# Down projection in rounded parts, causal mask as a select, x times step on ScalarE, with a new stage order

## The chip, the core and the metric

One core of one Trainium2 chip runs the whole program in one launch. The metric is the device time in microseconds (us), the median of several runs. One execution is also recorded by the profiler, and its records are what is read below. TensorE does the matrix products, VectorE (DVE in the records), ScalarE (ACT) and GpSimd (POOL) the elementwise work, SyncE (SP) issues the transfers.

## What is computed

16 sequences of 1024 tokens with 256 features. Each token is normalised; the result goes through a Mamba2 layer (4 heads of 128, state of 64) and, beside it, through a gated feed-forward layer (704 hidden features) whose inputs and weights are rounded to blocks of FP4. Both results are added to the input:

```python
x = L0_attn_u
xn = _layernorm(x, axis=-1)
x = x + attn(xn, ...) + ffn(xn, w_gate, w_up, w_down)

# attn, cut to what matters
zxbcdt = einsum('bld,od->blo', layernorm(u), l2norm(in_proj_w)) * DIM ** -0.5
x, B, C = silu(conv4(xBC)); dt = softplus(dt_raw + dt_bias)
decay = where(tri, exp(cum_i - cum_j), 0)
y = (C B^T * decay * dt) x + C exp(cum) state + D x
g = y * silu(z);  g = g * rsqrt(mean(g^2) + eps) * rms_w
out = einsum('bld,od->blo', g, l2norm(out_proj_w))

# ffn
h = silu(fp4(xn) @ fp4(w_gate)^T) * (fp4(xn) @ fp4(w_up)^T)
out = fp4(h) @ fp4(w_down)^T
```

The step dt multiplies x here (the operand xdt) rather than the scores. The triangle `tri` is the causal mask.

## The kernel before

The tokens are worked off in blocks of 512, two to a sequence and 32 in all, each of 4 tiles of 128 tokens. After a setup that turns and rounds the weights, every engine runs its own queue over the 32 blocks. The body of that queue is an order written out by hand in the code (function `body` under each engine) and holds the scan, the feed-forward and the output of this block mixed with the projection, convolution, step and first tile (tile 0) of the next one, whose names have `nxt` in the code. An engine takes its queue strictly in order; what holds it back are waits on semaphores. The eight PSUM banks are handed out by a list of `job` lines: a name may be written to its bank only after the last reader of the name before it in that bank.

Where precision is needed, TensorE works with two parts in a rounded 32-bit type (F32R in the code; the profile prints f32 for it on TensorE): a high part and the rest, and three products hi x hi, hi x lo, lo x hi (`thrice`). `in_proj` and `ffn_up` do so. The others work in plain float32, the down projection (line 759) and the out projection (line 768) among them.

The feed-forward goes like this for each tile t, each step by a queue of its own:

- `ffn_up` (TensorE, line 651) fills three banks, 512 + 512 + 384 columns: gate, up, and both their rests; `gates` (ScalarE, line 901) is the silu of 512 and of 192 columns, the second from the third bank.
- `h_make` (VectorE, lines 1514 to 1524) multiplies, takes the peak of each block of 16, a sixth of it, the reciprocal, and scales that by JUST_BELOW; `h_over_scale` (GpSimd, 1190), `h_round` (ScalarE, 977), `h_to_grid` (VectorE, 1528 and 1531), `h_times_scale` (GpSimd, 1195) round to FP4.
- `h_turn` (TensorE, 749) transposes into the banks ht(t,0) and ht(t,1), `h_turned` (ScalarE, 995) copies them to `ht` in three pieces.
- `output` (TensorE) is the down product with `wdown_t` (six pieces of k), the sum of squares (764), and the out projection; `rms` (VectorE, 1578), `rms_root` (GpSimd, 1199) and `output` (VectorE, 1587 and 1590) end it.

The scan: `steps` (TensorE, 663 and 665), `steps_in`, `steps_out`, `steps_end` (VectorE, 1448 to 1475) with `softplus` and `softplus_log` (ScalarE) give dt. `running_sums` and `log_decays` (TensorE, 675 to 697) give the sums; line 689 writes seg, line 691 adds a large negative number above the diagonal with a product of the identity and `never_r`, and line 697 gives cum. `decays` (ScalarE, 957) are four exponentials of 128 columns a tile and `carries` (965) two of 512 a block. `convolved`, `other_taps` (VectorE, 1503) and `silu_x` (ScalarE, 937) are the convolution. `scan_in` (TensorE, 707 to 713) transposes x and forms the scores, and waits for all five silu_x of the block. `scan_operands` (VectorE, 1540 and 1546) makes xdt and bw, `attend` (GpSimd, 1221 and 1225) att and ce, `scan_out` (TensorE, 724 to 737) y; `with_skip`, `carry_on` (VectorE), `gated`, `add_squares`, `keep` (GpSimd) and `square` (ScalarE, 982) follow.

ScalarE evaluates its functions with tables. Silu needs another table than Exp, and a load (ACT_TABLE_LOAD in the records, put in by the compiler) stands ahead of the first use after the other. The end of ScalarE's body, with the next block's tile 0 in it, is

```python
                    gates(nxt, 0)
                    silu_x(nxt, other, (4,))
                h_turned(at, 3)
                square(at, 3)
                if more:
                    carries(nxt, 0)
                    decays(nxt, 0)
```

and that of TensorE's is ffn_up(nxt, 0), h_turn(at, 3), log_decays(nxt, 0), scan_in(nxt, 0), log_decays(nxt, 1), output(at, 3).

## Time and profile before

| | us |
|---|---|
| median of three runs | 2380.61 (2378.88 to 2384.29) |
| the profiled execution | 2381.41 |
| its span, first to last instruction | 2379.7 |
| TensorE busy | 2280.0 (96%) |
| VectorE busy | 1937.7 (81%) |
| ScalarE busy | 1418.7 (60%) |
| GpSimd busy | 1382.4 (58%) |

The page divides the span into 40 slices. TensorE is idle in the first, busy six tenths of the second, and at nine tenths or more in all that follow but the last; its granted clock is at nine tenths or more except in the second slice. A record of a matmul is longer than what it holds the engine up, since matmuls overlap: the chain of waits, which counts from the start of one to the start of the next, is the better measure of what a product costs. A table load is 1283 ns each time.

### The profile page before, as it was taken

Reading aid. Unit: us, or ns where it says so; the run is one execution under the profiler, and the core shown is the slowest. Engines: PE = TensorE matmul, PEld = TensorE weight load, DVE = VectorE, ACT = ScalarE, POOL = GpSimd, SP = SyncE. Lnnn points to the kernel's source line nnn. Section 1 sums busy time; section 2 is a strip of 40 time slices with the busy share of each in tenths; the row PEclk is TensorE's granted clock in tenths of the full one; section 3 lists DMA queues with packets and bytes.
Section 4 is the critical chain, followed back from the end, with each engine's and each line's share of the span. In section 5 each row is a group of like instructions: output and inputs, shape, how many; then the busy total and the mean of one; then the engine's idle time right before and its main releaser. Section 6 shows DMA issues by size and latency. Waiting matters only on the chain.

```text
span 2379.7 us, 44220 instructions
## 1 busy us (share of the span) xinstructions
PE 2280.0 (96%) x13378; PEld 1887.0 (79%) x13378; DVE 1937.7 (81%) x3769; ACT 1418.7 (60%) x2948; POOL 1382.4 (58%) x1289
## 2 busy tenths in 40 slices
PE   0699999999999999999999999999999999999998
PEld 0588888888888888888888888888888888888886
DVE  7678888887888888788888888888788888878884
ACT  2556666656666656666656666656666665666662
POOL 5056565565655566655666655565655656665554
PEclk9899999999999999999999999999999999999999
DMA  3000110010110010111001011001011001011000
GB/s 101 16 17 28 35 34 26 17 34 28 34 35 27 18 32 28 35 34 35 17 25 35 28 35 34 26 17 35 29 34 35 25 17 35 28 35 34 25 16 10
DMA packets 63896, 70.91 MB, mean 30 GB/s; under 512 B 4844, under 2 KB 56816, under 8 KB 63600
## 3 DMA queue, kind: packets, MB, share of 16 engines
q1 hardware_dynamic: 61560, 66.80, 9.5%
q8 instruction: 140, 2.29, 0.4%
q14 instruction: 156, 1.28, 0.2%
q10 hardware_dynamic: 2040, 0.54, 0.1%
HBM read 37.97 MB, written 16.78 MB: 23 GB/s over the span
## 4 chain that ended last, share of the span: by engine, by line
PE 72%; DVE 8%; issue 8%; POOL 7%; ACT 4%; DMA 0%; SPq 0%; DVEq 0%; ACTq 0%; POOLq 0%
PE bank L651 16%; PE bank L641 13%; PE bank L759 12%; PE bank L768 8%; PE bank L737 4%; PE bank L749 3%; PE bank L724 2%; PE bank L732 2%; PE bank L707 2%; POOL hv L1195 2%; POOL hv L1190 2%; PE bank L628 1%; PE bank L764 1%; PE bank L697 1%; PE bank L689 1%
## 5 line engine op out<-in xcount | busy, mean ns | idle before, releaser
L759 PE MATMUL bank<-wdown_t,ht 128*128 128x256 f32 (+1 forms) x1536 | 384.7, 392 | 4.0 <-ACT ht L995 1.9
L1503 DVE SCALAR_TENSOR_TENSOR xcs<-xraw,cw,xcs 128x512 f32<-128x512 f32 x480 | 368.6, 806 | 3.8 <-ACT xcs L930 2.8
L1199 POOL TENSOR_TENSOR rg<-rq,minus_half 128x1 f32<-128x1 f32 x128 | 97.9, 765 | 443.3 <-DVE rq L1578 443.3
L759 PEld LDWEIGHTS bank<-wdown_t,ht 128*128 128x128 f32 (+1 forms) x1536 | 271.8, 190 | 81.2 <-issue 49.2
L651 PE MATMUL bank<-wgu_hi,xqt_hi 128*128 128x512 f32 (+1 forms) x768 | 299.5, 390 | 2.2 <-DVE less_sum L1488 1.2
L651 PE MATMUL bank<-wgu_lo,xqt_hi 128*128 128x512 f32 (+1 forms) x768 | 287.2, 374 | 0.0
L651 PE MATMUL bank<-wgu_hi,xqt_lo 128*128 128x512 f32 (+1 forms) x768 | 286.9, 374 | 0.0
L1190 POOL TENSOR_TENSOR hv<-hv,hrs 128x704 f32<-128x704 f32 x128 | 177.7, 1388 | 148.4 <-DVE hrs L1524 144.5
L641 PE MATMUL bank<-u2t_hi,win_hi 128*128 128x512 f32 x576 | 246.2, 427 | 14.2 <-ACT arena L957 7.7
L768 PE MATMUL bank<-wout_t,g 128*128 128x256 f32 x1024 | 252.6, 389 | 0.0
L977 ACT ACTIVATE he<-hv 128x704 bf16<-128x704 f32 x128 | 102.4, 800 | 243.6 <-POOL hv L1190 243.6
L1195 POOL TENSOR_TENSOR hv<-hv,hs 128x704 f32<-128x704 f32 x128 | 195.7, 1529 | 57.8 <-DVE hv L1531 57.8
L641 PE MATMUL bank<-u2t_lo,win_hi 128*128 128x512 f32 x576 | 229.2, 398 | 0.0
L641 PE MATMUL bank<-u2t_hi,win_lo 128*128 128x512 f32 x576 | 227.7, 395 | 0.0
L1206 POOL TENSOR_TENSOR g<-g,arena 128x512 f32<-128x512 f32 x128 | 170.1, 1329 | 72.1 <-DVE g L1559 72.1
L1514 DVE TENSOR_TENSOR hv<-sg,bank 128x512 f32<-128x512 f32 (+1 forms) x256 | 127.4, 518 | 102.4 <-ACT sg L901 69.1
L901 ACT ACTIVATE sg<-bank 128x512 f32<-128x512 f32 (+1 forms) x256 | 118.8, 464 | 143.4 <-PE bank L651 142.7
L1221 POOL TENSOR_TENSOR att<-arena,scm 128x512 f32<-128x512 f32 x128 | 164.0, 1281 | 68.5 <-ACT scm L972 68.5
L1528 DVE SCALAR_TENSOR_TENSOR hv<-he,hv 128x704 f32<-128x704 bf16 x128 | 114.0, 890 | 108.6 <-ACT he L977 108.6
L768 PEld LDWEIGHTS bank<-wout_t,g 128*128 128x128 f32 x1024 | 184.8, 190 | 19.8
L1211 POOL TENSOR_TENSOR gsq<-gsq 128x256 f32<-128x256 f32 x128 | 109.4, 855 | 125.1 <-ACT gsq L982 124.1
L937 ACT ACTIVATE xcs<-xcs 128x512 f32<-128x512 f32 x160 | 100.7, 630 | 111.1 <-DVE xcs L1503 110.2
(192 smaller groups left out, 5706.1 us busy)
## 6 DMA issues: line engine op xcount, KB each, us to landing
u_norm<-in_L_attn_u SPq DMA_DIRECT2D x32, 512.0 KB, 3.6
u_in<-in_L_attn_u SPq DMA_DIRECT2D x32, 512.0 KB, 3.5
out<-u_in SPq DMA_DIRECT2D x32, 512.0 KB, 3.0
arena<-xcs SPq DMA_DIRECT2D x96, 128.0 KB, 2.4
arena<-in_L_attn_in_proj_w SPq DMA_DIRECT2D x1, 1152.0 KB
hv<-in_L_ffn_w_down SPq DMA_DIRECT2D x1, 704.0 KB, 9.7
arena<-in_L_ffn_w_gate SPq DMA_DIRECT2D x1, 640.0 KB, 8.4
arena<-in_L_ffn_w_up SPq DMA_DIRECT2D x1, 640.0 KB, 9.9
```

The lines of the kernel that those rows point to most:

```text
L641: mm = nc.tensor.matmul(banks[b][:, :], wt[:, k, col:col + P], x[:, k, :], start=(n == 0), stop=(n == 3 * KT - 1))
L651: mm = nc.tensor.matmul(banks[b][:, 0:c1 - c0], x[:, k, t * P:(t + 1) * P], wt[:, k, c0:c1], start=(n == 0), stop=(n == 3 * KT - 1))
L759: nc.tensor.matmul(banks[b][:, DIM:2 * DIM], ht[0:w, t % 2, k, :], wdown_t[0:w, k, :], start=(k == 0), stop=(k == FT - 1))
L768: mm = nc.tensor.matmul(banks[b][:, 0:DIM], g[:, t % 2, m], wout_t[:, m, :], start=(m == 0), stop=(m == ZT - 1))
L901: act.activation(sg[:, c0:c1], banks[b][:, 0:c1 - c0], ACT.Silu).then_inc(sg_done.sem, 1)
L1190: pool.tensor_tensor(v, v, spread(hrs[:, t % 2], HB), ALU.mult).then_inc(hv_done.sem, 1)
L1195: pool.tensor_tensor(v, v, spread(hs[:, t % 2], HB), ALU.mult).then_inc(hq_done.sem, 1)
L1206: pool.tensor_tensor(g[:, t % 2], g[:, t % 2], zs[:, :, t * P:(t + 1) * P], ALU.mult).then_inc(g_done.sem, 1)
L1221: pool.tensor_tensor(att[:, t % 2], decay[:, t], scm[:, t % 2].unsqueeze(1).broadcast_to((P, HEADS, P)), ALU.mult).then_inc(att_done.sem, 1)
L1503: dve.scalar_tensor_tensor(out=xc[h][:, m, :], in0=xraw[:, m, j:j + BLOCK], scalar=cw[:, m, j:j + 1], in1=xc[h][:, m, :], op0=ALU.mult, op ...
L1514: dve.tensor_tensor(hv[:, t % 2, c0:c1], sg[:, c0:c1], banks[b][:, from_:from_ + c1 - c0], ALU.mult).then_inc(h_done.sem, 1)
L1528: dve.scalar_tensor_tensor(out=hv[:, t % 2], in0=he[:, :], scalar=FLOOR, in1=hv[:, t % 2], op0=ALU.max, op1=ALU.add).then_inc(htm_done.sem, 1)
```

## The change

Down projection. Its operand ht and its weights are split in a high and a low part, and three products of the rounded type take the place of one in float32. ScalarE's copy writes the high part, and a new VectorE step, `h_rest`, subtracts it from the bank for the low part; the bank is free after that.

Mask. Line 691 goes, with its constants. GpSimd, after the product that makes att, sets what lies above the diagonal to zero with `affine_select`, in place, as an instruction of its own with a wait between.

x times step. ScalarE makes xdt with four scaled copies of 128 columns (`x_steps`) in place of one VectorE product. The scaling by JUST_BELOW moves from VectorE to GpSimd.

Order. The bodies of all four engines and the bank list are written anew. The descriptor scratch of the program is set to 4096 bytes.

```diff
-        wdown_t = sb("wdown_t", [P, FT, DIM])
+        wdown = [sb("wdown_hi", [P, FT, DIM], F32R), sb("wdown_lo", [P, FT, DIM], F32R)]
...
-        ht = sb("ht", [P, 2, FT, P])
+        ht = [sb("ht_hi", [P, 2, FT, P], F32R), sb("ht_lo", [P, 2, FT, P], F32R)]
...
+        job(6, "q", 0, of_next=True)
...
+        job(6, "ht", 2, 0)
...
+        job(5, "ht", 3, 0)
...
+        job(5, "cum", 1, of_next=True)
...
                     nc.tensor.matmul(banks[b][:, :], tile_row[:, t], sums[:, :, :].rearrange("k h i -> k (h i)"),
-                                     start=True, stop=False)
-                    nc.tensor.matmul(banks[b][:, :], ident_r[:, :], never_r[:, :].unsqueeze(1).broadcast_to((P, HEADS, P)),
-                                     start=False, stop=True).then_inc(bank.filled_sem[b], 1)
+                                     start=True, stop=True).then_inc(bank.filled_sem[b], 1)
...
-                    nc.tensor.matmul(banks[b][:, DIM:2 * DIM], ht[0:w, t % 2, k, :], wdown_t[0:w, k, :],
-                                     start=(k == 0), stop=(k == FT - 1))
+                    for n, (h_, w_) in enumerate(((0, 0), (1, 0), (0, 1))):
+                        nc.tensor.matmul(banks[b][:, DIM:2 * DIM], ht[h_][0:w, t % 2, k, :], wdown[w_][0:w, k, :],
+                                         start=(k == 0 and n == 0), stop=(k == FT - 1 and n == 2))
...
+            def x_steps(at, h, t):
+                b = bank.of("xtok", t)
+                act.wait_ge(*dt_done.at(at))
+                act.wait_ge(*bank.filled(at, "xtok", t))
+                place, last = two_before(at, t)
+                act.wait_ge(*bank.filled(place, "y", last, 1))
+                for m in range(HEADS):
+                    ins = act.activation(xdt[:, t % 2, m], banks[b][:, m * P:(m + 1) * P], ACT.Copy, scale=dts[:, h, t, m:m + 1])
+                ins.then_inc(xdt_done.sem, 1)
...
+                pool.tensor_scalar(hrs[:, t % 2], hrs[:, t % 2], JUST_BELOW, None, ALU.mult).then_inc(hscale_done.sem, 1)
...
-                                   ALU.mult).then_inc(att_done.sem, 1)
+                                   ALU.mult).then_inc(product_done.sem, 1)
+                pool.wait_ge(*product_done.at(at, t))
+                pool.sem_inc(waited, 1)
+                pool.affine_select(out=att[:, t % 2], in_=att[:, t % 2], compare_op=ALU.is_ge, fill=0.0, base=0,
+                                   pattern=[[0, HEADS], [1, P]], channel_multiplier=-1).then_inc(att_done.sem, 1)
...
+            def h_rest(at, t):
+                for part_, k0, k1, rows in ((0, 0, 4, P), (1, 4, FT - 1, P), (1, FT - 1, FT, FR)):
+                    b = bank.of("ht", t, part_)
+                    dve.wait_ge(*ht_hi_done.at(at, 2 * t + part_))
+                    c0 = (k0 - 4 * part_) * P
+                    ins = dve.tensor_tensor(ht[1][0:rows, t % 2, k0:k1].rearrange("p k i -> p (k i)"),
+                                            banks[b][0:rows, c0:c0 + (k1 - k0) * P],
+                                            ht[0][0:rows, t % 2, k0:k1].rearrange("p k i -> p (k i)").bitcast(F32),
+                                            ALU.subtract)
+                    if k1 != FT - 1:
+                        ins.then_inc(ht_done.sem, 1)
```

The later half of the new orders (`at` is this block, `nxt` the next), as the code reads after the change:

```
TensorE  steps(nxt) scan_in(3) ffn_up(3) scan_out(2) in_proj x 1,2,3(nxt) output(1) turn q(nxt)
         running_sums(nxt) h_turn(2) scan_out(3) output(2) ffn_up(nxt,0) log_decays(nxt,0)
         h_turn(3) scan_in(nxt,0) log_decays(nxt,1) output(3)
ScalarE  gates(3) x_steps(3) square(1) softplus softplus_log score_out(3) convolved 2,3 h_round(3)
         convolved 4 silu_x 0 turned q silu_x 1 sums_high h_turned(2) square(2) silu_x 2 silu_x 3
         square(3) gates(nxt,0) decays(nxt,0) silu_x 4 decays(nxt,1) h_turned(3) carries(nxt,0)
         h_round(nxt,0) decays(nxt,2) carries(nxt,1) score_out(nxt,0) skips decays(nxt,3) x_steps(nxt,0)
GpSimd   x_times_scale(nxt) h_times_scale(2) add_squares(1) h_over_scale(3) rms_root(1) attend(3)
         gated(2) add_squares(2) rms_root(2) gated(3) keep(3) h_times_scale(3) h_over_scale(nxt,0)
         add_squares(3) rms_root(3)
VectorE  h_to_grid(2) steps_in tap x_to_grid h_rest(1) h_make(3) with_skip(2) carry_on(2) tap
         steps_out scan_operands(3) steps_end 3 taps h_to_grid(3) rms(1) tap rest q output(1)
         h_rest(2) 2 taps with_skip(3) 5 taps rms(2) tap sums_low output(2) tap carry_on(3)
         h_make(nxt,0) h_rest(3) h_to_grid(nxt,0) rms(3) output(3) scan_operands(nxt,0)
```

## Rows read from the trace of the kernel before

**Rows 1.** The page, part 1: busy time, share of the span, instructions.
```profile
PE 2280.0 (96%) x13378; PEld 1887.0 (79%) x13378; DVE 1937.7 (81%) x3769; ACT 1418.7 (60%) x2948; POOL 1382.4 (58%) x1289
```

**Rows 2.** TensorE's waits: total us, times, longest us.
```profile
PE bank L611 <- DVEq L1392: 64.8, 1, 64.8
PE bank L641 <- ACT arena L957: 7.7, 1, 7.7
```

**Rows 3.** Chain of waits, three stretches: start us, us, what.
```profile
120.33 2.92 PE bank L641 x6
...
1082.64 2.79 PE bank L759 x12
...
1100.67 3.81 PE bank L651 x18
1104.49 0.66 PE bank L749 x6
...
1105.38 0.23 PE bank L691
...
1106.07 0.47 PE bank L697 x4
...
1108.74 3.02 PE bank L759 x12
...
2316.34 1.40 PE bank L641 x6
```

**Rows 4.** Groups by line and form, TensorE: count, busy us, mean ns, idle.
```profile
L759 PE MATMUL bank<-wdown_t,ht 128*128 128x256 f32 x1280 | 304.5, 385 | 4.0 <-ACT ht L995 1.9
...
L697 PE MATMUL bank<-sums,own_cols 128*128 128x256 f32 x256 | 40.7, 281 | 0.3 <-DVE hv L1514 0.3
```

**Rows 5.** VectorE in order of time: start us, us, what, idle before.
```profile
1070.82 0.17 DVE L1448 TENSOR_TENSOR dtr<-bank,dtb_bc 128x16 f32<-128x16 f32 x1
...
1071.23 0.92 DVE L1453 SCALAR_TENSOR_TENSOR dtn<-dtr 128x16 f32<-128x16 f32 x1
...
1089.93 0.15 DVE L1578 TENSOR_SCALAR rq<-bank 128x1 f32<-128x1 f32 x1
...
1092.36 1.29 DVE L1439 TENSOR_TENSOR xqt_lo<-bank,xqt_hi 128x512 fp32r<-128x512 f32 x2
```

**Rows 6.** ScalarE in order of time, end of one block.
```profile
1104.52 0.33 ACT L901 ACTIVATE sg<-bank 128x192 f32<-128x192 f32 x1 [1.82 <-PE bank L651]
1104.75 0.62 ACT L937 ACTIVATE xcs<-xcs 128x512 f32<-128x512 f32 x1
1105.27 0.90 ACT L995 ACTIVATE ht<-bank 128x512 f32<-128x512 f32 x3
...
1106.70 1.28 ACT L965 ACT_TABLE_LOAD   x1
...
1108.49 1.13 ACT L957 ACTIVATE arena<-bank,less_sum 128x128 f32<-128x128 f32 x4
1109.49 0.62 ACT L965 ACTIVATE arena<-bank 128x512 f32<-128x512 f32 x1
```

**Rows 7.** Groups by line and form, GpSimd.
```profile
L1221 POOL TENSOR_TENSOR att<-arena,scm 128x512 f32<-128x512 f32 x128 | 164.0, 1281 | 68.5 <-ACT scm L972 68.5
...
L1123 POOL TENSOR_SCALAR_AFFINE_SELECT gsq<-gsq 36x512 f32<-36x512 f32 x1 | 0.6, 628 | 0.0
```

**Rows 8.** Stretches before the loop: us, busy (count) by engine, PEclk, DMA, GB/s.
```profile
core 0: us, PE busy (x) PEld busy (x) DVE busy (x) ACT busy (x) POOL busy (x), PEclk, DMA share, GB/s
104.00:108.00 4.00, 2.30 (x10) 1.43 (x9) 3.38 (x6) 2.48 (x5) 0.00 (x0) 1.00 0.43 131
108.00:111.00 3.00, 2.90 (x13) 2.80 (x14) 1.74 (x5) 1.69 (x2) 1.04 (x1) 0.55 0.00 0
```

**Rows 9.** TensorE in order of time, end of the span.
```profile
2366.65 0.87 PE L749 MATMUL bank<-ident,hv 128*128 128x128 f32 x6 [1.62 <-POOL hv L1195]
2368.31 4.52 PE L759 MATMUL bank<-wdown_t,ht 128*128 128x256 f32 x12 [0.79 <-ACT ht L995]
```

More of the change, by code:

```diff
@@ L324, in build @@
-        job(2, "cum", 0, of_next=True)
-        job(5, "xtok", 0, of_next=True)
+        job(4, "ff", 2, 1)
+        job(7, "ff", 2, 2)
+        job(6, "u", 0, of_next=True)
+        job(1, "u", 1, of_next=True)
+        job(3, "xtok", 2)
+        job(0, "score", 2)
+        job(5, "out", 0)
+        job(2, "sumsq", 0)
+        job(3, "y", 1, 0)
+        job(4, "y", 1, 1)
+        job(6, "x", 4, of_next=True)
+        job(1, "x", 0, of_next=True)
+        job(0, "ht", 1, 0)
+        job(5, "ht", 1, 1)
@@ new lines, in build @@
+        job(3, "dt", of_next=True)
+        job(7, "xtok", 3)
+        job(4, "score", 3)
+        job(6, "ff", 3, 0)
+        job(3, "ff", 3, 1)
+        job(1, "ff", 3, 2)
+        job(0, "y", 2, 0)
+        job(5, "y", 2, 1)
+        job(7, "x", 1, of_next=True)
+        job(6, "x", 2, of_next=True)
+        job(3, "x", 3, of_next=True)
+        job(2, "out", 1)
+        job(1, "sumsq", 1)
+        job(6, "q", 0, of_next=True)
+        job(5, "q", 1, of_next=True)
+        job(3, "sums", of_next=True)
@@ new lines, in build @@
+        job(1, "back", of_next=True)
+        job(6, "ht", 2, 0)
+        job(4, "ht", 2, 1)
+        job(0, "y", 3, 0)
+        job(7, "y", 3, 1)
+        job(2, "out", 2)
+        job(4, "sumsq", 2)
+        job(5, "ff", 0, 0, of_next=True)
+        job(7, "ff", 0, 1, of_next=True)
+        job(6, "ff", 0, 2, of_next=True)
+        job(3, "seg", 0, of_next=True)
+        job(2, "seg", 1, of_next=True)
+        job(0, "cum", 0, of_next=True)
+        job(5, "ht", 3, 0)
+        job(3, "ht", 3, 1)
@@ L1022, in _ @@
             convolved(start, 0, (4,))
+            silu_x(start, 0, (0,))
             turned(start, "q", xqt[0], xqt_hi_done, None)
-            silu_x(start, 0, (0,))
+            silu_x(start, 0, (1,))
             sums_high(start)
-            silu_x(start, 0, (1,))
             silu_x(start, 0, (2,))
@@ L1044, in body @@
                 score_out(at, 1)
+                if more:
+                    halo(nxt, other)
                 gates(at, 1)
+                h_turned(at, 0)
+                x_steps(at, h, 1)
                 z_gates(at, (0, 1, 2))
-                h_turned(at, 0)
+                h_round(at, 1)
                 z_gates(at, (3,))
-                h_round(at, 1)
                 if more:
                     norm_again(nxt)
+                square(at, 0)
                 gates(at, 2)
                 score_out(at, 2)
-                square(at, 0)
+                x_steps(at, h, 2)
                 if more:
-                    halo(nxt, other)
                     turned(nxt, "u", u2t[0], u2t_hi_done, bank.filled(at, "z", ZT - 1))
@@ L1059, in body @@
                 if more:
-                    softplus(nxt)
-                    convolved(nxt, other, (0,))
-                    x_round(nxt)
-                square(at, 1)
-                h_turned(at, 1)
-                if more:
-                    convolved(nxt, other, (1,))
+                    convolved(nxt, other, (0,))
+                    convolved(nxt, other, (1,))
+                    x_round(nxt)
+                h_turned(at, 1)
+                gates(at, 3)
+                x_steps(at, h, 3)
+                square(at, 1)
+                if more:
+                    softplus(nxt)
                     softplus_log(nxt)
-                gates(at, 3)
                 score_out(at, 3)
-                h_round(at, 3)
                 if more:
@@ L1611, in _ @@
             other_taps(start, 0, (3,), (2,))
+            sums_low(start)
             other_taps(start, 0, (4,), (2,))
@@ L1656, in body @@
                     other_taps(nxt, other, (1,), (0,))
+                    steps_out(nxt)
+                scan_operands(at, h, 3)
+                if more:
+                    steps_end(nxt, other)
                     other_taps(nxt, other, (0,), (1,))
                     other_taps(nxt, other, (1,), (1,))
+                    other_taps(nxt, other, (0,), (2,))
                 h_to_grid(at, 3)
@@ L1682, in body @@
                     other_taps(nxt, other, (4,), (2,))
+                carry_on(at, h, 3)
+                if more:
                     h_make(nxt, 0)
-                carry_on(at, h, 3)
+                h_rest(at, 3)
                 if more:
```

244 lines of the change are left out of this document (97 added, 147 removed).

## The prediction

> **What bounds the kernel now.** I read the page first, then TensorE's waits, then the chain of waits through one block, then ScalarE in order of time. By the page TensorE is busy 96% of the span [rows 1]. By its waits, nearly all of the rest is one wait of 64.8 us in the setup and one of 7.7 us ahead of the loop [rows 2]; every other is under 2 us in total. So in the loop nothing but TensorE's own queue counts. The first block starts at 120.33 and the last at 2316.34 [rows 3], with 31 periods between: 70.84 us for one. 63.4 us follow, and 1.7 us lie outside the span of the profiled execution (2381.41 us in all, 0.8 above the median of the three runs, which is within their spread). The sum below is made against 2381.4.
>
> **What the change takes from TensorE.** Pitches, not record lengths, are what counts, and the chain gives them. A float32 down product costs two instructions for each of its six pieces: 1280 records of the full form for 128 tiles of five such pieces [rows 4], the sixth being half as deep. The 12 take 2.79 to 3.02 us [rows 3], 11.6 us in a block (two products near the one end, two near the other). The new one is 18 instructions of 256 columns in the rounded type. Rows of just that form exist: the cum products of line 697, one record each [rows 4], four in 0.47 us [rows 3], 0.1175 each, with a fresh weight load each time. 18 x 0.1175 = 2.12 us for a tile, 8.5 for a block: 3.1 less. At worst the weight loads don't overlap in a run of 18 and all is lost again; four in a row show no sign of it. The mask product (line 691) is 0.23 us [rows 3] four times: 0.92 less. With TensorE alone a block is 70.84 - 3.1 - 0.9 = 66.8 us.
>
> **What it adds elsewhere, by load.** VectorE gets a subtraction of 704 columns a tile, about 1.25 us (two of 128x512 take 1.29, [rows 5], so 0.65 for the first part, at most as much for the two small ones), and loses the x times step product and a small scale step, together about 1.1: no change. ScalarE gets four 128x128 copies a tile with a scale, by the exponentials of that shape 1.00 us from one group to the next [rows 6]: +4 us a block. GpSimd gets the select of 512 columns, 0.63 us by the select with as many columns (over fewer partitions) at the setup, at most the 1.28 of the product over the same tile [rows 7], and the small scale step. By load alone nobody overtakes 66.8 us. By order somebody does.
>
> **The moved steps: the end of ScalarE's block.** Before, this queue holds gates(0), silu_x(4), h_turned(3), square(3), then one table load and the exponentials. In [rows 6] it can be seen: gate at 1104.52, silu at 1104.75, the ht copies at 1105.27, table load at 1106.70. The operand of tile 3's down product is there when TensorE arrives. After the change the queue is gates(0), decays(0), silu_x(4), decays(1), h_turned(3). Silu and Exp alternate, and each alternation loads a table: 1.28 us, and the next activation starts 1.30 after the load does [rows 6]. scan_in(0) waits for silu_x(4), output(3) for h_turned(3) and then VectorE's new h_rest(3). From the end of ffn_up(0), all in sequence: second gate 0.37; load 1.30; four exponentials 1.13; load 1.30; silu 0.62; load 1.30; exponentials to the next group 1.00; first ht copy 0.60 (as the silu of that shape); h_rest 1.25 and handing over 0.07. That is 8.9 us [rows 5, 6]. Beside it TensorE has from the end of ffn_up (1104.48) to output(3) (1108.74) 4.26 us, less 0.92 for the mask: 3.3 us [rows 3]. It waits 5.6 us in every block, whatever the rest does. Bank 5 holds the same line: cum(1) needs it from ht(3,0), so log_decays(1) can't fill the gap. Block: 66.8 + 5.6 = 72.4, already over 70.84.
>
> By the Trainium skill (ScalarE: Activation LUTs, What ACT_TABLE_LOAD costs) a switch of sets costs the load of about 1283 ns and some 1380 ns of drain, and its rule is to batch calls by set, which speaks against this order. The row agrees on the load and shows 0.02 us where the drain would be.
>
> **Stalls further up the block.** attend(3) now stands behind h_over_scale(3) and rms_root(1), and rms_root(1) behind VectorE's rms(1). VectorE's stretch from the first operation on dt to rms(1) is 19.1 us before (1070.82 to 1089.93, [rows 5]); in the new order the step h_to_grid(2) and the product leave it and one tap and h_rest(1) enter. Port contention moves it too: a 16-column operation takes 0.92 us there [rows 5]. I put it at 15 to 19. Root, product, select and ce on GpSimd come after, 3.4 us. TensorE has about 18 us between the end of steps and the ce products of scan_out(3), by pitches as in [rows 3]. That is a stall of 0 to 4 us. The q transposes' bank 6, which h_turn(2) takes over after rest q, and h_rest(2) ahead of output(2) end at about the same time, so they don't add. Another 0.7 us or so comes from square(3), now ahead of gates(0): it waits for gated(3), which waits on GpSimd for rms_root(2), which waits for rms(2) behind seven taps of VectorE. Below nothing neither can go. I take 2.0 for both, the middle of the bounds: 74.4.
>
> **The clock.** A TensorE that stands still for about 6 of 9 us in each block may lose its clock. At the start 2.30 us of work in 4 came ahead of a stretch with a granted clock of 0.55, that is the lower level, 1.2 GHz, for most of it [rows 8]. At the end the last down product, after two waits of 1.62 and 0.79 us, takes 4.52 us [rows 9] where 3.02 is usual [rows 3]. So 1.5 us a block, between 0 and 2.2: 75.9.
>
> **Outside the loop.** Before the loop two more table loads (2.6) and four scaled copies (1.0) stand against a shorter TensorE part; down weights are now moved twice, by both engines (about 1), and x work ahead of steps: +2.2, between -1 and +5. The tail loses 3 us of down and gains h_rest and the select on its chains: +0.6, between -3 and +3. The smaller descriptor scratch and the SyncE queue, whose c moves now wait for attend(3) at the latest and still end well ahead of scan_in(0), cost nothing. **Sum:** 120.3 + 2.2 + 31 x 75.9 + 64.0 + 1.7 = 2541 us.
>
> **The rivals.**
> - *The same queue with less on top* (clock holds, or no stalls upstream): 72.4 to 75 us a block, 2430 to 2510. For it: the clock stayed 1.00 in a 4 us stretch at the start with 2.30 us of work [rows 8]. Chance 0.27.
> - *VectorE is late as well.* The select holds GpSimd longer and VectorE's small operations wait for it, as the 0.92 us row does [rows 5]; the stretch reaches its upper bound and so does the clock: 77 us and more, 2575 up. Chance 0.11. By the Trainium skill (SBUF — State Buffer, SBUF: two separate sides) VectorE and GpSimd share a pair of ports under an exclusive lock; a length of 0.92 us for 16 columns agrees with that.
> - *TensorE stays the bound, the other side.* If the 8.9 us from the end of ffn_up(0) to output(3) were under 3.3, nothing would show: 66.8 us a block, 2381.4 - 32 x 4.0 + 2.2 = 2256. It decides at 3.3 + 4.0 = 7.3 us: with a shorter chain the block is under 70.84. Against it: in-order engines and three loads that the silu and exponential rows force. Chance 0.06.
> - *The reloads don't happen* (one table serves both): the chain is 3.9 shorter, TensorE's gap too short for the clock to fall, 70.5 us, 2374: too near to no change to say more. Against it: silu, and then a load ahead of the exponentials, stand in the same queue before [rows 6]. Chance 0.03.
> - *A switch in the middle of full work costs more than the one seen.* The load of [rows 6] came where ScalarE had little behind it. If each of the three took twice 1.28, a block would be 3.8 us longer, 79.7: 2660. Against it: the 0.02 us behind the load. Chance 0.03. The Trainium skill's figure for a switch, named above, is of this size.
>
> **How the numbers follow.** The forecast, 75 to 77 us a block, has 0.50. Slower holds 0.50 + 0.27 + 0.11 + 0.03 = 0.91; the case without reloads splits; the TensorE-bound case is faster: faster 0.07, same 0.02. Within 0.2% is about what a measurement of this kernel can't tell from no change. The range goes from the floor (72.4, less 0.4 should the products run some five per cent quicker, with the lower ends outside the loop: 2420) to 78 us a block (2605), and leaves out the last three rivals and a part of the second.
>
> **What would show it.** In the new profile: down products at about 0.118 us pitch, 18 to a tile; six table loads a block in place of four, two between silu and exp near its end; waits of TensorE for ScalarE's xcs (line of silu_x) and for VectorE's ht_lo, about 3 us each, once a block; granted clock under 1 in the stretch with output(3); the period 75.9. The prediction fails if the waits are there but short, or if the period is near 67 (then a load or a queue position is read wrongly), or if the 256-column products take over 0.15 us.

## The result and the profile after

The changed kernel takes 2780.3 us (2779.7 to 2781.0), the kernel before beside it 2379.9: a ratio of 1.169, interval 1.167 to 1.170. The forecast was 2541 us within 2420 to 2605. The direction was right; the size was outside the range, 239 us above the forecast.

The page after, part 1 and the clock row of part 2, which answer to [rows 1]:

```profile
PE 2392.4 (86%) x14018; PEld 2013.8 (72%) x14018; DVE 1967.5 (71%) x3898; ACT 1647.8 (59%) x3527; POOL 1612.4 (58%) x1543
...
PEclk9889989899998989989899998989989899998999
```

TensorE falls from 96% to 86% of the span, yet it is busy 112 us longer although its work in the loop became less, and the clock row has an 8 in 13 of its 40 slices, where the kernel before has only nines behind the setup. Two losses, then: it waits, and it runs slower when it works. Its waits, as in [rows 2] (line waited at, last releaser, total, times, longest):

```profile
PE bank L762 <- POOL gsq L1229: 95.0, 31, 3.1
PE bank L610 <- DVEq L1412: 64.2, 1, 64.2
PE bank L704 <- ACT xcs L935: 52.7, 32, 3.8
PE bank L746 <- ACT arena L955: 46.8, 31, 1.7
PE bank L694 <- DVE ht_lo L1555: 45.4, 31, 2.1
PE bank L746 <- DVE xqt_lo L1457: 28.1, 31, 1.1
PE bank L640 <- DVE hv L1532: 16.0, 14, 1.2
...
PE bank L746 <- DVE bw L1570: 4.7, 12, 0.8
```

Without the setup's 64.2 these are 288.7 us, 9.3 for each of the 31 periods ("a block" from here on). In the names of the code: L762 is the sum of squares, L704 scan_in, L746 h_turn, L694 the cum product of log_decays(1), L640 in_proj. L704, L694 and the first L746 row lie in the forecast queue at the end of the block: 144.9, or 4.7 a block. The other four are further up: 143.8, or 4.6 a block. The largest of all, 3.1 us at the sum of squares of tile 2, was on no list of mine.

The chain of waits through the second half of one block (start, us, what):

```profile
1006.38 1.28 POOL att L1237
...
1012.89 3.63 POOL gsq L1229
...
1016.56 0.59 PE bank L762 x2
1017.15 3.62 PE bank L766 x8
1020.77 4.69 PE bank L650 x18
...
1033.19 0.70 DVE ht_lo L1555
...
1033.93 1.23 PE bank L694 x4
1035.16 4.14 PE bank L757 x18
1039.30 0.51 PE bank L762 x2
1039.81 3.46 PE bank L766 x8
```

The chain comes by attend(3), as forecast, but ends in an add (L1229) that took 3.63 us. Two pieces of the same view, from another place, where TensorE had been at work before:

```profile
1061.82 2.31 PE bank L757 x18
...
1064.45 1.83 PE bank L766 x8
```

The same instructions take two lengths. The output projection (L766 x8) takes 3.62 and 3.46 us behind the two stalls and 1.83 elsewhere; the down product (L757 x18) 4.14 against 2.31. ffn_up (L650 x18) takes 4.69 against 3.81, the cum products (L694) 1.23 against 0.47 [rows 3], and the sum of squares (L762 x2) 0.59 and 0.51 against 0.31. The view by stretches says why; its columns are those of [rows 8], the clock is the third number from the end:

```profile
1010.00:1017.00 7.00, 3.91 (x30) 3.57 (x29) 6.18 (x12) 1.35 (x3) 5.69 (x3) 0.91 0.25 56
1017.00:1021.00 4.00, 4.00 (x11) 3.19 (x12) 1.90 (x5) 1.26 (x2) 3.58 (x4) 0.50 0.00 0
...
1026.00:1034.00 8.00, 3.93 (x20) 2.71 (x18) 2.52 (x7) 7.93 (x17) 2.85 (x4) 0.71 0.00 1
1034.00:1039.60 5.60, 5.60 (x24) 5.15 (x24) 2.05 (x4) 5.60 (x16) 0.00 (x0) 0.50 0.00 0
```

From 1017 to 1021 and from 1034 to 1039.6 TensorE is busy all the time at 0.50, the lower level (1.2 GHz). Of the 7 us ahead of the first it had worked 3.91, of the 8 ahead of the second 3.93. The excess of the listed pieces over their fast lengths is 1.79 + 0.88 + 0.28 at the first place and 0.76 + 1.83 + 0.20 + 1.63 at the second: 7.4 us in this block.

Not every block loses as much. In the one before it ffn_up is almost at its fast length again:

```profile
934.23 3.35 PE bank L766 x8
937.58 3.85 PE bank L650 x18
```

and the output projection at that block's end takes 1.97 by its record. The blocks go by turns: the mean granted clock is 0.93 from 875 to 958.5 us and 0.88 from 958.5 to 1042. TensorE's busy time in the loop, weighted by what the granted clock lacked, gives 5.5 and 7.6 us by turns, 6.5 us a block over the 31. This weighting makes the loss of the kernel before 0.1 us a block.

The books of one block: the first one starts at 120.32, the last at 2710.87, so the period is 83.57. Less 9.3 of waits and 6.5 of clock, 67.8 is left, where the prediction had 66.8 for TensorE alone. So the clock and the waits further up have to be explained first, and then 1.0 us of TensorE's own.

Why the sum of squares waits. VectorE in order of time, and GpSimd in the same stretch:

```profile
1012.80 3.38 DVE L1521 SCALAR_TENSOR_TENSOR xcs<-xraw,cw,xcs 128x512 f32<-128x512 f32 x5
```

```profile
1012.89 3.62 POOL L1229 TENSOR_TENSOR gsq<-gsq 128x128 f32<-128x128 f32 x1
```

A GpSimd add of 128 columns takes 3.62 us. It begins 0.09 us after VectorE's run of five taps and ends 0.33 after the run does (1012.80 + 3.38 = 1016.18). (A tap is one product-and-add of the convolution, 128x512, with two inputs in SBUF.) The first theory: an instruction of GpSimd that reads SBUF is held off while VectorE runs instructions with two inputs in SBUF, and not for one of them but for the whole unbroken run.

### The profile page after: what moved, and what is told of

It is laid out like the page before. It is cut to its first block, busy times and chain, and to the rows that moved or that the text cites. A ratio compares the mean times of both kernels' runs of the same rounds, so it can differ in the third digit from the quotient of the medians.

```text
span 2778.0 us, 46943 instructions
## 1 busy us (share of the span) xinstructions
PE 2392.4 (86%) x14018; PEld 2013.8 (72%) x14018; DVE 1967.5 (71%) x3898; ACT 1647.8 (59%) x3527; POOL 1612.4 (58%) x1543
## 3 DMA queue, kind: packets, MB, share of 16 engines
q8 instruction: 141, 2.31, 0.4%
## 4 chain that ended last, share of the span: by engine, by line
PE 46%; POOL 21%; issue 17%; DVE 8%; ACT 6%; SPq 0%; DMA 0%; POOLq 0%; ACTq 0%; DVEq 0%
PE bank L650 12%; PE bank L640 8%; PE bank L766 8%; PE bank L757 5%; POOL gsq L1229 5%; POOL gsq L1227 3%; POOL hv L1206 3%; PE bank L734 3%; POOL hv L1211 2%; POOL xv L1164 2%; POOL att L1237 2%; ACT L955 2%; POOL g L1222 1%; DVE xv L1363 1%; DVE xv L1366 1%
## 5 line engine op out<-in xcount | busy, mean ns | idle before, releaser
L1521 DVE SCALAR_TENSOR_TENSOR xcs<-xraw,cw,xcs 128x512 f32<-128x512 f32 x480 | 339.5, 744 | 0.5 <-issue 0.3
L766 PE MATMUL bank<-wout_t,g 128*128 128x256 f32 x1024 | 327.9, 476 | 0.0
L650 PE MATMUL bank<-wgu_hi,xqt_hi 128*128 128x512 f32 (+1 forms) x768 | 309.6, 403 | 2.4 <-DVE xqt_lo L1457 2.4
L650 PE MATMUL bank<-wgu_lo,xqt_hi 128*128 128x512 f32 (+1 forms) x768 | 292.7, 381 | 0.0
L650 PE MATMUL bank<-wgu_hi,xqt_lo 128*128 128x512 f32 (+1 forms) x768 | 291.4, 379 | 0.0
L1555 DVE TENSOR_TENSOR ht_lo<-bank,ht_hi 128x512 fp32r<-128x512 f32 (+2 forms) x384 | 135.7, 409 | 184.7 <-ACT ht_hi L1003 184.7
L766 PEld LDWEIGHTS bank<-wout_t,g 128*128 128x128 f32 x1024 | 235.8, 242 | 37.2
L757 PE MATMUL bank<-wdown_hi,ht_hi 128*128 128x256 f32 (+1 forms) x768 | 259.9, 338 | 1.6 <-DVE ht_lo L1555 1.6
L640 PE MATMUL bank<-u2t_hi,win_hi 128*128 128x512 f32 x576 | 240.4, 417 | 17.6 <-DVE hv L1532 16.0
L757 PE MATMUL bank<-wdown_hi,ht_lo 128*128 128x256 f32 (+1 forms) x768 | 238.7, 311 | 0.0
L757 PE MATMUL bank<-wdown_lo,ht_hi 128*128 128x256 f32 (+1 forms) x768 | 238.5, 311 | 0.0
L640 PE MATMUL bank<-u2t_lo,win_hi 128*128 128x512 f32 x576 | 229.1, 398 | 0.0
L640 PE MATMUL bank<-u2t_hi,win_lo 128*128 128x512 f32 x576 | 227.6, 395 | 0.0
L1203 POOL TENSOR_SCALAR hrs<-hrs 128x44 f32<-128x44 f32 x128 | 42.4, 331 | 270.7 <-DVE hrs L1540 270.7
L757 PEld LDWEIGHTS bank<-wdown_hi,ht_hi 128*128 128x128 f32 (+1 forms) x768 | 168.9, 220 | 22.9 <-issue 7.2
L746 PE MATMUL bank<-ident,hv 128*128 128x128 f32 (+1 forms) x768 | 113.3, 277 | 83.3 <-ACT arena L955 46.8
```

The source lines that it names most:

```text
L640: mm = nc.tensor.matmul(banks[b][:, :], wt[:, k, col:col + P], x[:, k, :], start=(n == 0), stop=(n == 3 * KT - 1))
L650: mm = nc.tensor.matmul(banks[b][:, 0:c1 - c0], x[:, k, t * P:(t + 1) * P], wt[:, k, c0:c1], start=(n == 0), stop=(n == 3 * KT - 1))
L746: mm = nc.tensor.transpose(banks[b][0:w, q * P:(q + 1) * P], hv[:, t % 2, k * P:k * P + w], ident[:, :])
L757: nc.tensor.matmul(banks[b][:, DIM:2 * DIM], ht[h_][0:w, t % 2, k, :], wdown[w_][0:w, k, :], start=(k == 0 and n == 0), stop=(k == FT - 1 ...
L766: mm = nc.tensor.matmul(banks[b][:, 0:DIM], g[:, t % 2, m], wout_t[:, m, :], start=(m == 0), stop=(m == ZT - 1))
L1521: dve.scalar_tensor_tensor(out=xc[h][:, m, :], in0=xraw[:, m, j:j + BLOCK], scalar=cw[:, m, j:j + 1], in1=xc[h][:, m, :], op0=ALU.mult, op ...
```

## The experiments

**1 to 3: the two stalls, each alone and both.** The first kernel puts ScalarE's end of block back to one switch of tables ahead of h_turned(3) (`after` is the changed kernel):

```diff
                     gates(nxt, 0)
-                    decays(nxt, 0)
                     silu_x(nxt, other, (4,))
-                    decays(nxt, 1)
+                    decays(nxt, 0)
                 h_turned(at, 3)
                 if more:
+                    decays(nxt, 1)
                     carries(nxt, 0)
```

> The changed kernel with the end of ScalarE's body put as gates(0), silu_x(4), decays(0), h_turned(3), decays(1): one load between silu and exp where there were three, and h_turned(3) ahead of decays(1). Theory (the stalls at the block's end are this queue, and the clock falls because TensorE stands still there and at the sum of squares): the waits for ScalarE's silu (1.65 us a block) and for the low part of ht (1.46) go, the one for decays(0) (1.5) stays within 1 us, the wait at the sum of squares (3.06) stays; the clock loss of output(3), about 3.7 us, goes at least in part. Period 83.6 less 3 to 7: total 2560 to 2690. Rival (the period is set by the chain through GpSimd and VectorE further up, and TensorE only waits elsewhere instead): 2740 to 2780.

The second makes VectorE wait, ahead of the five taps, for GpSimd's adds of tile 2:

```diff
                 with_skip(at, 3)
                 if more:
+                    dve.wait_ge(*gsum_done.at(at, 2))
+                    dve.sem_inc(waited, 1)
                     other_taps(nxt, other, (4,), (0,))
```

> The changed kernel with one wait more: VectorE waits for GpSimd's sum of squares of tile 2 before its run of five convolution taps. Theory (GpSimd's two adds take 1.70 and 3.63 us in that place because VectorE's unbroken run of taps keeps it from the shared port, and TensorE's 3.06 us at the sum of squares follow from that): the adds take 0.7 to 1.7 and 0.5 us, VectorE is held up 0.5 to 1 us, TensorE's wait falls under 0.7 us a block and with it the clock loss in the out projection of tile 2 and ffn_up(0), about 2.7 us; period less 3 to 6, total 2590 to 2690. Rival (the adds are long for another reason, or the chain before them, attend(3) behind rms_root(1), sets the time): the adds stay long or TensorE's wait stays over 2 us, total 2750 or more.

The third has both edits.

> Both edits together. Theory: waits of TensorE under 4 us a block in all, the clock hardly falls (mean over 0.97), period 70 to 73: total 2370 to 2460. If the clock loss comes from anything else than the standing still (the new mix of products, say), waits shrink but the mean clock stays under 0.94 and the total over 2520.

Measured, each run once, the kernel before at 2379.4 on that chip: 2615.4, 2625.1 and 2468.3 us, mean granted clock 0.945, 0.932 and 0.979 (0.908 in the changed kernel). Kernels of this document that ran several times spread by 0.4% at most, so gains of this size need no second run. The first two lie in their expected ranges; the third is 8 us above its own, with the clock where it was expected. The gains over 2780.3 are 165 and 155 us, and both together give 312: they add almost exactly (320), so the two stalls are separate. The waits of the first kernel:

```profile
PE bank L746 <- ACT arena L955: 62.8, 31, 2.0
```

Scan_in's wait (52.7) shrinks to one of 3.8 us ahead of the loop and the wait for ht_lo leaves the list; the one for the exponentials at h_turn grows from 46.8 to 62.8. Net the waits fall by some 78 us, half of what the time falls; the other half is clock (by the weighting above 4.0 us a block where it was 6.5). Here is the end of a block in the first kernel's chain; the output projection is fast again, the down product (2.85) only in part:

```profile
976.50 2.85 PE bank L757 x18
...
979.66 1.83 PE bank L766 x8
```

In the second kernel the group of the 128-column adds is:

```profile
L1229 POOL TENSOR_TENSOR gsq<-gsq 128x128 f32<-128x128 f32 x128 | 58.8, 459 | 10.0
```

0.459 us on average, where the changed kernel has 1.226, and the wait of 95.0 is gone. VectorE was not made faster, only kept from starting; TensorE gets its sum of squares 3 us sooner a block, and 5.0 us a block are won. That is more than the stall, by the clock again (4.1 us a block lost to it in place of 6.5).

**4: the clock by itself.** Products on data that is there in any case, whose result is overwritten, keep TensorE at work in the two stalls. Nothing else is given an earlier place; only the wait for the bank moves ahead of them:

```diff
+                if t == 2:
+                    for n in range(12):
+                        nc.tensor.matmul(banks[b][:, 0:512], wgu_hi[:, 0, 0:P], wgu_hi[:, 0, 0:512], start=True, stop=True)
                 pe.wait_ge(*gsum_done.at(at, t))
```

and six of them likewise in scan_in(0), ahead of its wait for ScalarE.

> The changed kernel with products that nothing reads, put where TensorE stands still: 12 of 512 columns ahead of the wait for the sum of squares of tile 2, 6 ahead of scan_in(0). They write a bank that is overwritten afterwards, so the output is untouched. Theory (the clock falls because TensorE stands still): the chains stay, the granted clock rises from 0.908 to over 0.97, the out projection of tiles 2 and 3 goes back from 3.5 us to about 1.85 and the down product of tile 3 from 4.1 to 2.3; the period loses 4 to 7 us: total 2560 to 2660. Rival (the clock falls by a total of work or by the mix): the clock stays at or under 0.91 and the total at 2780 or more.

Measured, run once: 2651.0 us with a granted clock of 0.980, 129 us (4.2 a block) below the changed kernel for 18 additional products a block. The adds of GpSimd are as late as before (1228 ns on average). The chain of that kernel, from the late add on:

```profile
974.12 1.83 PE bank L772 x8
975.95 3.84 PE bank L650 x18
...
989.01 3.35 PE bank L760 x18
...
992.88 3.62 PE bank L772 x8
```

At the first place all is back at full clock (1.83, 3.84). At the second the six products weren't enough in this block: the wait for ht_lo (68.9 us, 31 times) still leaves TensorE idle, and the output projection behind it takes 3.62. Over the loop the clock costs 1.3 us a block here, and nothing in 13 of the 31. So it is idleness that costs the clock, not the kind of work, and the clock alone, with every stall as it was, is worth at least 4.2 us a block.

**5 to 8: the parts without the new order.** The same edits laid into the order and banks of the kernel before: all three parts, the down product with h_rest alone, the mask alone, and x_steps with GpSimd's small scale step alone.

```diff
                 if more:
                     other_taps(nxt, other, (0,), (0,))
+                h_rest(at, 1)
                 h_make(at, 3)
```

(h_rest(0) likewise ahead of with_skip(0), h_rest(2) ahead of with_skip(3), h_rest(3) behind h_make(nxt, 0); x_steps(0) and x_steps(3) stand behind score_out of their tile, x_steps(1) behind gates(1), x_steps(2) ahead of h_round(2).)

> All parts of the change (three products and h_rest, the select, x times step on ScalarE, the small scale step on GpSimd) in the order and the bank list of the kernel before, with h_rest and x_steps put where that order leaves room. Theory (the parts are a gain for TensorE, the new order is what costs): TensorE's queue falls from 70.8 to about 67.6 us a block (a tile's down product measured at 2.31 us in the changed kernel, not 2.12), h_rest ahead of output(2) and output(3) stalls it about 1.3: 68.9, clock at 0.99, total 2300 to 2350. Rival (the parts themselves, by GpSimd's select, ScalarE's copies and the port that VectorE and GpSimd share, make the chains too long in any order): waits of over 5 us a block, clock under 0.96, total over 2450.

> The kernel before with the down projection as three products alone, h_rest on VectorE on top of its other work. Theory: 2.3 us less on TensorE a block, 1.0 to 2.0 back as waits for the low part of ht: total 2330 to 2375. Rival (VectorE becomes the bound with 5 us more): over 2420.

> The kernel before with the mask as GpSimd's select alone. Theory: 0.92 us less on TensorE a block and nothing late: total 2345 to 2360. Rival (the select of 0.64 us and the wait in it make ce or the sums of squares late): 2385 or more.

> The kernel before with x times step as four ScalarE copies and the small scale step on GpSimd, nothing else. TensorE's queue is the same. Theory: within 0.5% of the kernel before, 2370 to 2392. Rival (ScalarE's 4 us more a block make a gate or an ht copy late): 2400 or more.

| parts in the old order | us | ratio to before, interval | clock |
|---|---|---|---|
| all three | 2452.2 | 1.0301 (1.0284 to 1.0319) | 0.987 |
| down product | 2519.8 | 1.0589 (1.0568 to 1.0610) | 0.975 |
| mask | 2382.5 | 1.0011 (1.0001 to 1.0021) | 0.995 |
| x times step | 2400.5 | 1.0088 (1.0067 to 1.0108) | 0.992 |

So of the 400 us of the change some 328 are its order (2780.3 - 2452.2), and 72 remain with the order undone. My theory had wanted all three at or under 2350, and fell; its rival (over 2450) had the time, though not its signs, as the clock is 0.987 where it had wanted under 0.96. Alone, none pays: the down product lands in its rival's range (over 2420), the x times step at the edge of its rival's (2400 or more), the mask between its two. The smaller descriptor scratch of the change is no part of this: a later kernel that has it, and otherwise only fills that nobody reads, takes what the kernel before takes (2381.2, below). The down product shows why. Its TensorE waits:

```profile
PE bank L761 <- DVE g L1573: 58.0, 32, 3.2
PE bank L652 <- DVE ht_lo L1541: 48.6, 32, 1.7
PE bank L713 <- DVE ht_lo L1541: 24.0, 31, 0.9
```

VectorE is busy 2077.1 us in it, 139 more than before [rows 1], for the subtraction, and the banks of ht are free only when it has been done. TensorE, whose work became less, now waits for VectorE at three places. With the x times step taken from VectorE as well (and the mask; VectorE 1920.3 with all three) the time falls by 68 us, though that part alone costs 21. The parts pay for one another, but not enough. With the x times step alone VectorE is busy 1766.9 us, 171 less than before, and TensorE waits more all the same, at in_proj: 20.4 us for VectorE's hv and 13.6 for ScalarE's exponentials, where it waited 0.4 and 7.7 before. The mask alone takes 21.1 us from TensorE's busy time (2258.9 against 2280.0), 0.66 a block where I had reckoned 0.92. As much comes back as waits, most of it for ScalarE's carries behind their table load:

```profile
PE bank L755 <- ACT arena L961: 15.1, 31, 0.5
```

The other is 5.5 us in 31 times, for VectorE's state at L693.

**9: an order of my own for all three.** ScalarE as in the first kernel with carries(0) ahead of the exponentials, h_make(1) and carry_on(3) sooner on VectorE, the banks of ht, out and some neighbours exchanged, and attend(3) and add_squares in front of the small roots on GpSimd, of which this is the core:

```diff
-                rms_root(at, 1)
                 attend(at, 3)
+                keep(at, h, 3)
+                rms_root(at, 1)
                 gated(at, 2)
                 add_squares(at, 2)
-                rms_root(at, 2)
                 gated(at, 3)
...
+                add_squares(at, 3)
+                rms_root(at, 2)
```

> All parts of the change, and its order with the places mended that held TensorE: h_turned(3) ahead of the first table load and carries(0), its bank (ht(3,1)) no longer behind seg(0); the q copies ahead of silu_x(0); attend(3) and keep(3) ahead of rms_root(1), gated(3) ahead of rms_root(2), square(2) and square(3) earlier, carry_on(3) right after with_skip(3); ten bank numbers changed to suit. Theory (the parts gain for TensorE and only the order costs): the end of the block stalls about 1.1 us in place of 4.6, the sum of squares none, bank 6 and cum(0) under 0.5 each, the clock stays over 0.985; period 69 to 71: total 2330 to 2390. Rival (the parts make chains that no order can hide): waits of TensorE over 3 us a block, total over 2430.

Measured: 2503.7 us, ratio 1.0519 (1.0502 to 1.0537), clock 0.979. A miss (2330 to 2390 was expected), and worse than the third kernel (2468.3) and than the parts in the old order (2452.2). None of TensorE's larger waits in the loop is for ScalarE now; VectorE is late instead (busy 2042.2 against 1967.5). The rows show it paying at the same run of five taps; VectorE, then GpSimd:

```profile
997.26 6.12 DVE L1521 SCALAR_TENSOR_TENSOR xcs<-xraw,cw,xcs 128x512 f32<-128x512 f32 x5
```

```profile
998.31 1.83 POOL L1211 TENSOR_TENSOR hv<-hv,hs 128x704 f32<-128x704 f32 x1
...
1001.37 0.79 POOL L1229 TENSOR_TENSOR gsq<-gsq 128x128 f32<-128x128 f32 x1
```

Here GpSimd gets its turns, and the five taps take 6.12 us in place of 3.38. In the changed kernel it was the other way about. So a long run of taps doesn't always shut GpSimd out: in the kernel before, too, the same add for tile 2 stands beside a run of taps and takes 0.78 us.

**10: the one part that can pay.** The mask alone, and carries(0) ahead of square(3) on ScalarE, which is the wait that the mask had run into:

```diff
                 h_turned(at, 3)
-                square(at, 3)
                 if more:
                     carries(nxt, 0)
+                square(at, 3)
+                if more:
                     decays(nxt, 0)
```

> The mask alone as GpSimd's select in the order of before, as already run, and on ScalarE carries(0) ahead of square(3). In the run without that, TensorE's 0.92 us a block came back as waits, most of it for carries(0), whose table load stands behind h_turned(3) and square(3) and whose bank output(3) needs. Theory (the order of before has a chain just behind TensorE's queue, so that a saving there turns into a wait): the wait for carries(0), 0.49 us a block, goes and the total falls by 10 to 20 us, to 2362 to 2372. Rival (something else comes due at the same time): no more than 5 us less, 2377 to 2384.

Measured: 2373.6 us (2370.7 to 2374.5) against 2378.6, ratio 0.9978 (0.9968 to 0.9987). It beats both kernels, by 0.2% only, and falls between the two ranges expected (2362 to 2372, and 2377 to 2384). TensorE's busy time is 2255.3, 24.7 us less than before; of that 5 arrive. The wait for carries is gone from the list, and a part has moved on to in_proj (L639 <- issue, 13.4 us in 14 times).

**11 and 12: what VectorE and GpSimd do to each other.** Both are the kernel before with more work for GpSimd behind the adds of squares of tile 2, which nobody reads: three products of 128x512, or eight fills of 128x512 bf16 without an input.

```diff
                 add_squares(at, 2)
+                for n in range(3):
+                    pool.tensor_tensor(spare_out[:, n], spare[:, :], spare[:, :], ALU.mult)
                 rms_root(at, 2)
```

```diff
                 add_squares(at, 2)
+                for n in range(8):
+                    pool.memset(spare_out[:, n], 1.0)
                 rms_root(at, 2)
```

> The kernel before, plus, on GpSimd in every block behind the adds of squares of tile 2, three products of 128x512 fp32 from one spare tile of SBUF into another that nobody reads. GpSimd idles some 3.7 us about there, and three such products take 3 x 1.28 = 3.8 us by the rows. The theory that the port that VectorE and GpSimd share is nearly as loaded as TensorE (about 64 of 73 us a block are GpSimd's two-input instructions and VectorE's of two SBUF inputs) has the load rise to 68: VectorE's taps and h_to_grid become longer, TensorE gets new waits for VectorE, and the time goes to 2400 to 2460. The rival, that GpSimd's own queue is what matters, gives this kernel the same time as the next one. If neither counts, 2380 to 2385.

> The kernel before, plus, at the same place of GpSimd's queue, eight fills with a constant (128x512 bf16, no input), which should hold GpSimd for about as long as the three products of the other kernel, 3 to 4.2 us. The theory of the shared port: no instruction of VectorE becomes longer through them, and the time stays at 2378 to 2395. The rival, that GpSimd's queue is what matters whatever it does in it: the same time as with the three products, within 5 us.

Measured: 2419.3 us with the products, ratio 1.0166 (1.0149 to 1.0183), and 2381.2 us with the fills, ratio 1.0008 (0.9998 to 1.0018). In one block with the products, GpSimd and VectorE:

```profile
1110.60 4.38 POOL L1277 TENSOR_TENSOR spare_out<-spare 128x512 f32<-128x512 f32 x3
1115.92 0.99 POOL L1202 TENSOR_TENSOR rg<-rq,minus_half 128x1 f32<-128x1 f32 x1 [0.95 <-DVE rq L1583]
```

```profile
1109.36 4.71 DVE L1508 SCALAR_TENSOR_TENSOR xcs<-xraw,cw,xcs 128x512 f32<-128x512 f32 x4
```

and with the fills:

```profile
1092.28 3.79 POOL L1275 MEMSET spare_out<- 128x512 bf16 x8
1096.06 0.99 POOL L1200 TENSOR_TENSOR rg<-rq,minus_half 128x1 f32<-128x1 f32 x1
```

```profile
1091.06 3.15 DVE L1506 SCALAR_TENSOR_TENSOR xcs<-xraw,cw,xcs 128x512 f32<-128x512 f32 x4
```

The same four taps take 4.71 us beside the products and 3.15 beside the fills; over the kernel the 480 taps take 417.1 us with the products and 368.6 with the fills, just what they take before. TensorE's only new wait is h_turn for the h product of GpSimd, which comes behind all this: 43.3 us in 32 times. That is the whole loss of 40. GpSimd itself is not the late one: behind the products its root waits 0.95 us for VectorE's rq, which stands behind the taps, and behind the fills it starts at once. So it isn't the length of GpSimd's queue that counts, as 3.8 us of fills are free; it is what the instruction reads. The size in my theory was too large all the same: I had counted the full length of GpSimd's two-input instructions as time taken from VectorE (3.84 for three products), and 1.56 us was taken, 0.52 for each. How a product shares with a tap, and when GpSimd is shut out instead, these runs don't tell.

By the Trainium skill (SBUF — State Buffer, SBUF: two separate sides) the pair of ports that both use is a lock that whichever starts first holds for one whole instruction, and a VectorE instruction with two SBUF inputs counts only against a GpSimd instruction that reads SBUF. The fills agree with the last part. The changed kernel doesn't agree with the first: one tap of the run takes 0.68 us, and the 128-column add lost 3.16 (3.62 less 0.46) to five of them. The measurement decides: here the hold went on from instruction to instruction.

## Why the prediction was wrong

Point by point, by its own steps:

- **TensorE alone, 66.8.** Short by 1.0: 67.8 is left when waits and clock are taken off. A down tile takes 2.31 us (0.128 for a product), not 2.12, by which 0.8 us of the 3.1 that were to be saved don't arrive. The mask was put at 0.92, and alone it took 0.66 from TensorE's busy time.
- **The end of ScalarE's queue, 5.6.** The mechanism was right, row by row: gate, load, exponentials, load, silu, load, exponentials, ht copies. The 0.02 us behind a load that the forecast built on are in a row of the kernel before which stands between the load at 1106.70 (to 1107.98) and the exponentials in [rows 6]:

```profile
1108.00 0.60 ACT L965 ACTIVATE arena<-bank 128x512 f32<-128x512 f32 x1
```

  The ScalarE rows of the changed kernel, in the same form:

```profile
1025.83 1.28 ACT L955 ACT_TABLE_LOAD   x1
...
1028.29 1.28 ACT L935 ACT_TABLE_LOAD   x1
1029.58 0.63 ACT L935 ACTIVATE xcs<-xcs 128x512 f32<-128x512 f32 x1
1030.23 1.28 ACT L955 ACT_TABLE_LOAD   x1
...
1032.54 0.91 ACT L1003 ACTIVATE ht_hi<-bank 128x512 fp32r<-128x512 f32 x3
```

  From the end of ffn_up (1025.46) it is 8.43 us to the end of h_rest's first piece (1033.89), which frees the bank of the cum product, and 8.81 to the end of all three (1033.19 + 1.08); the forecast was 8.9. The waits are 4.7 in the mean, not 5.6: 5.05 where TensorE does the work between them at full clock, and 4.07 in a block like this one, where part of that work runs at half its clock and so fills more of the same time. They also fall in three pieces where two were named: h_turn(3) waits too, 1.5 us, for the exponentials that still hold its bank. The first experiment takes away two of the three waits and wins 5.3 a block; the third, at h_turn(3), grows there from 1.5 to 2.0.
- **"Stalls further up the block", 2.0.** This term failed first. It was 4.6. I had the way through attend(3) and the roots, and bounds of 0 to 4 for it; but I took each engine's operations by their lengths when alone. The cost came two operations behind the ones I followed: the adds of squares, which GpSimd could not run beside five taps that the new order had put there. One row of [rows 5], 0.92 us for a 16-column operation beside others of 0.17, looked like such a hold, and it was used as a hint, not priced. The second experiment shows it: with the taps held back the stall is gone. The 0.9 us wait of h_turn(2) for xqt_lo I had said would not add to the other; it did, as the stall at the sum of squares lies behind it in TensorE's queue.
- **"The clock", 1.5, bounds 0 and 2.2.** This term failed by most: 6.5. The mechanism was right and the place as well, but it was priced as one slow down product [rows 9]. There are two such stalls in a block, as the one at the sum of squares brings its own. Behind that one the output projection is slow in every block and ffn_up in every other; behind the stall at the block's end the down product is slow in every block, and the output projection in every other. The fourth experiment shows it: with the stalls kept and TensorE busy in them, 129 us come back.
- **Outside the loop.** Startup +2.2: the first block starts at 120.32, so it was 0. The tail is 67.1 us long from the last block's start, where 64.0 stood.

- **A wait passed over.** The text says that behind the first two waits of [rows 2] every other is under 2 us in total. One of 5.9 us in 13 times, at in_proj and with no releaser named, isn't. It is 0.2 us a block and changes nothing in the forecast.

In the sum: the four terms of the block are off by +1.0, -0.9, +2.6 and +5.0, 7.7 together, and 31 x 7.7 = 239 us; start and tail add 0.9. Of the rivals, "VectorE is late as well" came nearest: it had the contention between GpSimd and VectorE and "2575 up", but as an addition of one microsecond a block and a chance of 0.11, and the range left most of it out. None of the signs of "the switch costs more" is there: each load takes 1.28 us and the next activation follows at once.

**Still open.** No order was found in which all three parts pay. The best is the old order with the three parts laid in, 2452.2 us, and its larger waits in the loop are for VectorE:

```profile
PE bank L650 <- DVE ht_lo L1552: 54.0, 32, 2.2
PE bank L757 <- DVE g L1580: 34.9, 32, 3.4
...
PE bank L709 <- DVE ht_lo L1552: 23.5, 31, 0.8
```

The best with the new order is the third kernel, 2468.3. Of its period of 73.5 us TensorE's own work is some 68.2, standing still 4.3 and the clock 1.0. Its largest wait is h_turn(3)'s for ScalarE's exponentials (40.9 us in 31 times), the next two are for VectorE (27.6 and 22.9). That VectorE's and GpSimd's mutual holds keep these kernels where they are is argued from the ninth kernel and from the last two, not shown for them.

## What to carry to other kernels

A wait on a saturated TensorE can cost more than its own length. Here 9.3 us of waits a block brought 6.5 of clock with them, and they lay together, 3 to 5 us of idle time at each of two places. Shorter or more scattered ones did not: the parts in the old order stand still 4.7 us a block and lose 0.4 to the clock, and the three products on GpSimd brought a wait of 1.35 and lost nothing. So add up the idle time at each place, and where it is long price what stands behind it with its slow lengths. When an order is changed, look not only for what waits for what, but for what will now run beside what: beside a long run of VectorE instructions with two SBUF inputs a short add on GpSimd became eight times as long here, and a wait ahead of the run can be worth 5 us where it stands. And taking work from the engine that bounds pays only as far as the next engine's queue: the mask took 25 us from TensorE's busy time, and 5 from the kernel's.

## What the runs showed of the hardware that was not expected

- An add of 128x128 on GpSimd took 3.62 us beside five VectorE taps in a row, 0.46 with the taps held back. In another order the same five taps took 6.12 us in place of 3.38, and GpSimd got through. Four taps took 4.71 us and three products 4.38 side by side; the taps took 3.15 beside fills, and three products at 1.28 each [rows 7] would be 3.84. Fills without an input left the taps as they were.
- Behind two stretches of 7 and 8 us in which TensorE had worked 3.9, it ran at 0.50 of its clock for 4.0 and 5.6 us of unbroken work. The loss went by turns from block to block, 5.5 and 7.6 us, though the order of the work is the same in each.
- Twelve products of 512 columns that nobody reads at one place and six at another took 129 us off 2780.
- Alternating silu and exp cost 1.28 us for each load: the next activation starts 0.01 to 0.02 us after it, also when ScalarE's queue is full.
